# Latent attention with a low-rank branch on 8 cores: U laid out rank-major, the output stage's first loads placed in the last head, four accumulators

## The chip, the cores and the metric

The kernel runs on all 8 cores of one Trainium2 chip. Each core computes 1024 of the 8192 output rows (four cores for each of the two batch entries), with the keys and values of its whole batch entry, and no data pass between the cores. The metric is the device time of one execution in microseconds (us), on the slowest core. Engines: PE is TensorE (PEld its weight loads), ACT ScalarE, DVE VectorE, POOL GpSimd, SP SyncE. POOL and SP only issue DMA transfers in the stretch at issue.

## What is computed

```
xn = layernorm(x)                                    # x: 2 x 4096 x 4096
q  = rmsnorm(xn @ w_qa) @ w_qb                       # 32 heads of 128 + 64 (rotary)
kv = xn @ w_kva                                      # 512 + 64 (rotary, shared by heads)
k_nope, v = heads of rmsnorm(kv[:512]) @ w_kvb       # 32 heads of 128 + 128
out = softmax(q k^T / sqrt(192)) v                   # per head, all 4096 keys
y  = x + out @ w_o                                   # w_o: 4096 x 4096
       + xn @ ((U * S) @ V^T)^T                      # rank 1024; U, V: 4096 x 1024
```

## The kernel before

The work of a core goes in three stages. In the first, to about 700 us, it projects all 4096 tokens to the compressed keys (k_cnT) and its own 1024 tokens to the compressed queries (q_cnT) and to h1sT = S * (xn @ V) transposed, the 1024-rank rows of the low-rank branch; k_cnT, q_cnT and h1sT stay in on-chip memory. In the second it goes through the 32 heads, in a loop from h = -1 to 31 of 32 steps each: step i computes the scores of head h for 512 queries and 256 keys, scores(), the exponential on ACT (into PT), and the P·V product, av(), one step behind; between them PE makes keys, queries and values of head h+1. In the last head (h = 31) there is no next head, so PE has scores and P·V alone. VectorE adds up the rows of PT (row_sum), sum_rows() adds them over partitions, ACT makes the reciprocal (recip), and head_out() writes half a head to oTs (v_o counts halves). SP stores each finished head to oT_st in device memory.

The third stage makes the output. It has 8 blocks j of 512 output columns and in each 8 units tc of 128 tokens. A unit n is 32 matmuls over the heads (L1038: a head's 128 rows of tokens against a slice of w_o) and 8 over the rank (L1043: h1sT against uT), 40 in all, into one accumulator of 128 x 512, out_ps; VectorE adds the residual xres and writes stage (L620), SP stores it. All of this is order written out by hand: each engine has one program, with waits on semaphores.

What stands around the change:

- attention_done() (L196) waits for t_l, s_rl and v_o of all 32 heads; PE, VectorE, POOL and SP call it before the output stage.
- POOL (gpsimd_program): loads with a cast from float32 to bfloat16. After the weights of head 31 it waits in attention_done(), then issues per block w_o (L360: 4 MB, rows of 512 columns) and U (L365: 1 MB, 512 output rows of 1024). From j = 2 on, w_o waits until block j-2 is done; u_tmp has one buffer and waits for the transposes.
- SP (sync_program): the store of head h-1 (L254), then from t_v complete the loads of heads 0 to 27 in seven transfers of 1 MB (L268), after the last head its store and the load of the last four (L271, L274), then per unit xres (L283) and the store (L286).
- PE (tensor_program): behind the last av() and sum_rows(), per block 32 transposes of U by matmuls with the identity (L1024) into two buffers, trps4, which VectorE copies to uT (L612); then the units. out_ps has two buffers, and unit n waits for the add of unit n-2.

Of the kernel before, what the change touches and what calls it, by code (L numbers as in the profile page):

```python
# [30 lines left out]
def build_program():  # L31
    nc = bass.Bass("TRN2", target_bir_lowering=False)

    def din(name, shape):
        return nc.dram_tensor(name, list(shape), F32, kind="ExternalInput").ap()
# [8 lines left out]
    w_kvb = din("w_kvb", (KVR, NH * KW))  # L44
    w_o = din("w_o", (NH * VD, D))
    U = din("U", (D, RANK))
    Sv = din("Sv", (RANK,))
# [9 lines left out]
    with ExitStack() as top:  # L57
# [78 lines left out]


        oTk = at("oTk", [128, 16 * TO], BF16, 2.53125)
        oTr = at("oTr", [128, 4 * TO], BF16, 38.53125)
        oTq = at("oTq", [128, 12 * TO], BF16, 46.53125)  # L140
        wo_buf = [at(f"wo{i}", [128, NH * 512], BF16, 90.53125 + 32 * i) for i in range(2)]
        u_tmp = at("u_tmp", [128, 4 * RANK], BF16, 154.53125)
        uT = [at(f"uT{i}", [128, RC * 512], BF16, 162.53125 + 8 * i) for i in range(2)]
        xres = [at(f"xres{i}", [128, 512], F32, 178.53125 + 2 * i) for i in range(2)]
        stage = [at(f"stage{i}", [128, 512], F32, 182.53125 + 2 * i) for i in range(2)]

# [5 lines left out]
        ssq_ps = s_ps[0]  # L152
        out_ps, trps4 = f_ps, av_ps

# [34 lines left out]
        d_wo = [sem(f"d_wo{i}") for i in range(2)]  # L189
        d_u = sem("d_u")  # L190
        d_xr = [sem(f"d_xr{i}") for i in range(2)]
        d_out = [sem(f"d_out{i}") for i in range(2)]
        t_ut, v_ut, t_out, v_out = sem("t_ut"), sem("v_ut"), sem("t_out"), sem("v_out")


        def attention_done(e):  # L196
            e.wait_ge(t_l, NH * NQC)
            e.wait_ge(s_rl, NH * NQC)
            e.wait_ge(v_o, NH * NQC)

# [35 lines left out]


        def sync_program(e):
            e.dma_start(out=ident_f32[:], in_=ident[:, :]).then_inc(d_c32, 16)
# [22 lines left out]
            e.wait_ge(t_qn, NH * 2)  # L262
            for k in range(7):
                hl = 4 * k + 3
                e.wait_ge(d_os[0], 16 * (hl // 2 + 1))
                e.wait_ge(d_os[1], 16 * (hl // 2 + 1))
                dst = oTk[:, 4 * k * TO:(4 * k + 4) * TO] if k < 4 else oTq[:, (4 * k - 16) * TO:(4 * k - 12) * TO]
                e.dma_start(out=dst.rearrange("p (c n) -> p c n", c=4),  # L268
                            in_=oT_st[4 * k:4 * k + 4, :, :].rearrange("c p n -> p c n")).then_inc(d_ot[k], 16)
            e.wait_ge(v_o, 2 * NH)  # L270
            e.dma_start(out=oT_st[NH - 1, :, :], in_=oTs[1][:]).then_inc(d_os[1], 16)  # L271
            e.wait_ge(d_os[0], 16 * NH // 2)
            e.wait_ge(d_os[1], 16 * NH // 2)
            e.dma_start(out=oTr[:].rearrange("p (c n) -> p c n", c=4),  # L274
                        in_=oT_st[28:32, :, :].rearrange("c p n -> p c n")).then_inc(d_ot[7], 16)
            attention_done(e)
            for j in range(NJ):
                for tc in range(TSO):
                    n = j * TSO + tc
                    pb = n % 2  # L280
                    if n >= 2:
                        e.wait_ge(v_out, n - 1)
                    e.dma_start(out=xres[pb][:], in_=x[tc * 128:(tc + 1) * 128, j * 512:(j + 1) * 512]  # L283
                                ).then_inc(d_xr[pb], 16)
                    e.wait_ge(v_out, n + 1)
                    e.dma_start(out=out[tc * 128:(tc + 1) * 128, j * 512:(j + 1) * 512],  # L286
                                in_=stage[pb][:]).then_inc(d_out[pb], 16)
            for pb in range(2):
# [3 lines left out]
        def gpsimd_program(e):  # L292
# [51 lines left out]
            for t in range(1, NH):  # L344
# [5 lines left out]
                if t % 2 == 0:  # L350
# [3 lines left out]
                    rotary_weights(k)  # L354
            attention_done(e)
            for j in range(NJ):
                wb = j % 2
                if j >= 2:
                    e.wait_ge(t_out, (j - 1) * TSO)
                e.dma_start(out=wo_buf[wb][:].rearrange("p (c m) -> p c m", c=NH),  # L360
                            in_=w_o[:, j * 512:(j + 1) * 512].rearrange("(c p) m -> p c m", p=128)
                            ).then_inc(d_wo[wb], 16)
                if j >= 1:
                    e.wait_ge(t_ut, j * RC)
                e.dma_start(out=u_tmp[:].rearrange("p (c m) -> p c m", c=4),  # L365
                            in_=U[j * 512:(j + 1) * 512, :].rearrange("(c p) m -> p c m", p=128)
                            ).then_inc(d_u, 16)

        def vector_program(e):
# [233 lines left out]


            attention_done(e)
            for j in range(NJ):
                wb = j % 2
                for rb in range(RC):
                    e.wait_ge(t_ut, j * RC + rb + 1)
                    if rb == 0 and j >= 2:  # L610
                        e.wait_ge(t_out, (j - 1) * TSO)
                    e.tensor_copy(uT[wb][:, rb * 512:(rb + 1) * 512], trps4[rb % 2][:]).then_inc(v_ut, 1)  # L612
                for tc in range(TSO):
                    n = j * TSO + tc
                    pb = n % 2
                    e.wait_ge(t_out, n + 1)
                    e.wait_ge(d_xr[pb], 16 * (n // 2 + 1))
                    if n >= 2:
                        e.wait_ge(d_out[pb], 16 * (n // 2))
                    e.tensor_tensor(stage[pb][:], out_ps[pb][:], xres[pb][:], ALU.add).then_inc(v_out, 1)  # L620

# [106 lines left out]
        def tensor_program(e):  # L728
# [158 lines left out]
            for h in range(-1, NH):  # L887
                t = h + 1
                w = t % 2
                for i in range(NST):  # L890
# [110 lines left out]
                    if h >= 0:  # L1001
# [7 lines left out]
                        if h * NST + i >= 1:  # L1009
                            av(h * NST + i - 1)  # L1010
            av(NH * NST - 1)
            sum_rows(2 * NH - 1)


            attention_done(e)
            for j in range(NJ):
                wb = j % 2
                e.wait_ge(d_u, 16 * (j + 1))
                for rb in range(RC):
                    n = j * RC + rb  # L1020
                    if n >= 2:
                        e.wait_ge(v_ut, n - 1)
                    for c4 in range(4):
                        i = e.matmul(trps4[rb % 2][:, c4 * 128:(c4 + 1) * 128],  # L1024
                                     u_tmp[:, c4 * RANK + rb * 128:c4 * RANK + rb * 128 + 128], ident_bf[:],
                                     start=(c4 == 0), stop=(c4 == 3), skip_group_check=True)
                    i.then_inc(t_ut, 1)
                e.wait_ge(d_wo[wb], 16 * (j // 2 + 1))
                for tc in range(TSO):
                    n = j * TSO + tc  # L1030
                    pb = n % 2
                    if n >= 2:
                        e.wait_ge(v_out, n - 1)
                    for c in range(NH):
                        if n == 0 and c % 4 == 0:
                            e.wait_ge(d_ot[c // 4], 16)
                        oT, cc = (oTk, c) if c < 16 else (oTq, c - 16) if c < 28 else (oTr, c - 28)
                        e.matmul(out_ps[pb][:], oT[:, cc * TO + tc * 128:cc * TO + tc * 128 + 128],  # L1038
                                 wo_buf[wb][:, c * 512:(c + 1) * 512], start=(c == 0), stop=False)
                    if tc == 0:  # L1040
                        e.wait_ge(v_ut, (j + 1) * RC)
                    for rc in range(RC):
                        i = e.matmul(out_ps[pb][:], h1sT[:, rc * TO + tc * 128:rc * TO + tc * 128 + 128],  # L1043
                                     uT[wb][:, rc * 512:(rc + 1) * 512], start=False, stop=(rc == RC - 1))
                    i.then_inc(t_out, 1)

# [50 lines left out]


# [28 lines left out]
```

## Time and profile before

| what | value |
|---|---|
| three timed runs | 3482.06, 3657.84 (median), 3844.96 us |
| profiled execution, its own time | 3478.57 us |
| span of its slowest core, core 0 | 3477.0 us |
| spans of the eight cores | 3470.3 to 3477.0 us |
| mean granted TensorE clock | 0.984 to 0.986 |
| PE matmul busy | 3323.0 us, 96% of the span |
| output stage, first w_o matmul to end of span | 2871.0 to 3477.0 us |

A granted clock of 1.00 is 2.4 GHz, 0.50 is 1.2 GHz. In a timeline each row is one instruction or a run of like ones: start, duration, engine, line, operation, output <- inputs, count, and in brackets the idle time of the engine ahead of it and what ended it. A row of a DMA issue gives the time of issuing, not that of the transfer. In the slices a digit is the busy share in tenths.

### The profile page before, as it was taken

The numbers are of one execution on the slowest core, as the hardware profiler recorded it, in microseconds if no ns is written. First come the engines' busy times: TensorE is split into PE (matmuls) and PEld (weight loads), VectorE is DVE, ScalarE is ACT, GpSimd is POOL, SyncE is SP. The second block draws the span as 40 slices with busy tenths as digits, with TensorE's granted clock in tenths as the row PEclk, the third lists the DMA queues.
The fourth block names the chain that finished last, engine by engine and source line by source line (L and its number), as shares of the span: only waits on it lengthen the run. The fifth ranks groups of instructions, "written<-read, shape, count | busy, mean of one in ns | idle before, by whom it ended". The sixth has DMA issues, their size and how long they took to land.

```text
span 3477.0 us, 59362 instructions; the slowest of 8 cores (3470.3 to 3477.0 us)
## 1 busy us (share of the span) xinstructions
PE 3323.0 (96%) x20820; PEld 1766.6 (51%) x21145; DVE 1739.6 (50%) x2229; ACT 1583.2 (46%) x2004; POOL 144.5 (4%) x180
## 2 busy tenths in 40 slices
PE   5999999999999999999999999999999939999999
PEld 4888544445555555555455455455455414444444
DVE  2444512166666666666676666666666631111111
ACT  0111100176676776777677677776766720000000
POOL 1000000000000000000000000000000000000000
PEclk9999999999999999999999999999999969999999
DMA  9965154121021021022012012111210175666551
GB/s 155 156 113 88 37 85 79 23 24 19 13 28 19 13 29 19 12 23 26 12 19 30 12 19 26 16 19 15 27 19 13 41 145 112 130 134 130 117 115 58
DMA packets 199131, 188.85 MB, mean 54 GB/s; under 512 B 107200, under 2 KB 162752, under 8 KB 194368
## 3 DMA queue, kind: packets, MB, share of 16 engines
q0 software_dynamic: 166144, 130.17, 27.3%
q1 hardware_dynamic: 32704, 54.88, 5.0%
q8 instruction: 182, 2.98, 0.3%
q14 instruction: 101, 0.83, 0.1%
HBM read 285.81 MB, written 25.17 MB: 89 GB/s over the span
## 4 chain that ended last, share of the span: by engine, by line
PE 89%; DVE 4%; issue 3%; DMA 3%; ACT 1%; POOL 0%; another core or an unknown queue 0%; DVEq 0%; ACTq 0%; POOLq 0%
PE fps L1038 13%; PE avps L878 12%; PE sps L862 12%; PE sps L861 11%; PE fps L796 8%; PE fps L911 6%; PE fps L954 6%; PE fps L922 5%; PE sps L739 3%; PE sps L738 3%; PE fps L1043 3%; PE fps L935 2%; DVE acc L520 2%; PE fps L740 2%; DMA X<-xb 1%
## 5 line engine op out<-in xcount | busy, mean ns | idle before, releaser
L724 ACT ACTIVATE PT<-sps 128x1024 bf16<-128x1024 f32 x1024 | 1048.3, 1024 | 586.3 <-PE sps L862 510.1
L520 DVE TENSOR_TENSOR acc<-acc,PT 128x1024 f32<-128x1024 f32 x896 | 1097.2, 1225 | 433.4 <-ACT PT L724 418.8
L862 PE MATMUL sps<-qropeM,ropeP 65*128 65x512 bf16 x2048 | 778.3, 380 | 2.1
L861 PE MATMUL sps<-qnopeT,knopeT 128*128 128x512 bf16 x2010 | 761.5, 379 | 0.2
L878 PE MATMUL avps<-PT,V1h 128*128 128x512 bf16 x1922 | 581.0, 378 | 18.2 <-ACT PT L724 6.0
L954 PEld LDWEIGHTS fps<-wkvb,k_cnT 128*128 128x128 bf16 x4096 | 270.9, 97 | 121.2 <-issue 0.7
L738 PE MATMUL sps<-w_kva_bf,X 128*128 128x290 bf16 x1024 | 295.3, 288 | 37.0 <-DMA X<-xb 30.5
L862 PEld LDWEIGHTS sps<-qropeM,ropeP 65*128 65x128 bf16 x2048 | 199.8, 98 | 245.1
L861 PEld LDWEIGHTS sps<-qnopeT,knopeT 128*128 128x128 bf16 x2048 | 200.5, 98 | 242.4 <-issue 0.2
L954 PE MATMUL fps<-wkvb,k_cnT 128*128 128x128 bf16 x4096 | 310.8, 219 | 0.6 <-ACT V1h L716 0.6
L620 DVE TENSOR_TENSOR stage<-fps,xres 128x512 f32<-128x512 f32 x64 | 44.3, 692 | 520.6 <-PE fps L1043 353.6
L739 PE MATMUL sps<-w_kva_bf,X 128*128 128x290 bf16 x1024 | 297.8, 291 | 0.0
L796 PE MATMUL fps<-X,wcol 128*128 128x512 bf16 x1280 | 282.7, 381 | 0.6
L911 PE MATMUL fps<-k_cnT,wkvb 128*128 128x512 bf16 x995 | 256.0, 378 | 1.4 <-ACT knopeT L692 0.4
L1038 PE MATMUL fps<-wo,oTk 128*128 128x512 bf16 x992 | 237.0, 391 | 3.0 <-issue 1.8
L740 PE MATMUL fps<-X 128*128 128x128 bf16 x1024 | 224.1, 219 | 0.0
L878 PEld LDWEIGHTS avps<-PT,V1h 128*128 128x128 bf16 x2048 | 159.8, 97 | 106.4 <-issue 35.1
L796 PEld LDWEIGHTS fps<-X,wcol 128*128 128x128 bf16 x1280 | 125.8, 98 | 151.8 <-issue 2.7
L692 ACT ACTIVATE knopeT<-fps 128x512 bf16<-128x512 f32 x256 | 152.3, 595 | 104.9 <-PE fps L911 104.9
L922 PE MATMUL fps<-q_cnT,wqn 128*128 128x512 bf16 x751 | 183.2, 378 | 0.2
L1038 PE MATMUL fps<-wo,oTq 128*128 128x512 bf16 x752 | 175.4, 379 | 0.8
L1038 PEld LDWEIGHTS fps<-wo,oTk 128*128 128x128 bf16 x1024 | 103.2, 101 | 127.5 <-issue 15.2
(131 smaller groups left out, 2559.5 us busy)
## 6 DMA issues: line engine op xcount, KB each, us to landing
wo<-w_o POOLq DMA_DIRECT2D x8, 4096.0 KB, 36.2
X<-xb POOLq DMA_DIRECT2D x15, 2048.0 KB, 21.2
wcol<-wcols POOLq DMA_DIRECT2D x20, 1024.0 KB, 7.9
xres<-x SPq DMA_DIRECT2D x64, 256.0 KB, 2.9
out<-stage SPq DMA_DIRECT2D x64, 256.0 KB, 2.0
wqn<-w_qb POOLq DMA_DIRECT2D x32, 384.0 KB, 7.3
wkvb<-w_kvb POOLq DMA_DIRECT2D x32, 256.0 KB, 4.4
oT_st<-oTs SPq DMA_DIRECT2D x32, 256.0 KB, 2.7
```

Of the source, the lines that this page charges most:

```text
L520: e.tensor_tensor(a[:], a[:], PT[g % 4][:], ALU.add).then_inc(v_add, 1)
L724: e.activation(PT[g % 4][:], s_ps[g % 2][:], AF.Exp, scale=SCALE).then_inc(s_exp, 1)
L738: e.matmul(kv_ps[i2][:, 0:KVH], xs, w_kva_bf[:, w:w + KVH], start=first, stop=last)
L739: e.matmul(kv_ps[i2][:, 512:512 + KVH], xs, w_kva_bf[:, w + KVH:w + KVP], start=first, stop=last)
L796: i = e.matmul(qu_ps[n % 2][:], w[:, c * 128:(c + 1) * 128], Xv[:, 2 * hf:2 * hf + 2, c, :], start=(c == 0), stop=(c == DC - 1), skip_grou ...
L861: e.matmul(o, knopeT[h % 2][:, k:k + 128], qnopeT[h % 2][:, q], start=True, stop=False)
L862: i = e.matmul(o, ropeP[:, k:k + 128], qropeM[h % 2][:, q], start=False, stop=True)
L878: i = e.matmul(av_ps[qc][:], V1h[h % 2][:, k:k + 128], PT[g % 4][:, u * 512:u * 512 + 512], start=(p == 0 and u == 0), stop=(p == 15 and u ...
L911: m = e.matmul(f_ps[i % 2][:], wkvb[w][:, c * KW:c * KW + ND], k_cnT[:, c * TB + i * 512:c * TB + i * 512 + 512], start=(c == 0), stop=(c ...
L922: m = e.matmul(f_ps[n][:], wqn[w][:, c * ND:c * ND + ND], q_cnT[:, c * TO + n * 512:c * TO + n * 512 + 512], start=(c == 0), stop=(c == QR ...
L954: m = e.matmul(f_ps[n % 2][:, slot * 128:(slot + 1) * 128], k_cnT[:, c * TB + ts * 128:c * TB + ts * 128 + 128], wkvb[w][:, c * KW + ND:c ...
L1038: e.matmul(out_ps[pb][:], oT[:, cc * TO + tc * 128:cc * TO + tc * 128 + 128], wo_buf[wb][:, c * 512:(c + 1) * 512], start=(c == 0), stop=F ...
```

## The change

- U arrives transposed, rank-major, as eight blocks (128 partitions x 8 x 512), and w_o as eight blocks (128 partitions x 32 x 512) that lie whole in memory; so a partition's part of a block is one run. The 32 transposes and 8 copies per block are gone; U is loaded straight into uT, with two buffers.
- attention_done() is gone. POOL issues the first U block right after the weights of head 31, and the first w_o block, in four transfers with a semaphore each, when the values of head 31 are made (t_v) and head 30's P·V products are done (t_av). The second blocks wait for the last P·V product and the last row sum (t_av, v_ls).
- SP loads heads 0 to 11 (oTq) in the loop's pass h = 30, when the last query projection is done (t_qn); heads 12 to 27 (oTk) when t_v is complete, then heads 28 and 29 (oTc). Heads 30 and 31 aren't stored any more: PE reads them from oTs.
- out_ps has four buffers, halves of the two score buffers. xres of unit n is issued before the store of unit n-1.
- PE makes the first 16 matmuls of unit 0 ahead of the last av(), the rest of unit 0 behind it, and then the last sum_rows(). The second half of head 31 is wanted in unit 4.

```diff
-        oTk = at("oTk", [128, 16 * TO], BF16, 2.53125)
-        oTr = at("oTr", [128, 4 * TO], BF16, 38.53125)
         oTq = at("oTq", [128, 12 * TO], BF16, 46.53125)
-        wo_buf = [at(f"wo{i}", [128, NH * 512], BF16, 90.53125 + 32 * i) for i in range(2)]
-        u_tmp = at("u_tmp", [128, 4 * RANK], BF16, 154.53125)
-        uT = [at(f"uT{i}", [128, RC * 512], BF16, 162.53125 + 8 * i) for i in range(2)]
+        oTk = at("oTk", [128, 16 * TO], BF16, 2.53125)
+        oTc = at("oTc", [128, 2 * TO], BF16, 34.53125)
+        wo_buf = [at("wo0", [128, NH * 512], BF16, 154.53125), at("wo1", [128, NH * 512], BF16, 90.53125)]
+        uT = [at("uT0", [128, RC * 512], BF16, 186.53125), at("uT1", [128, RC * 512], BF16, 122.53125)]
...
-        out_ps, trps4 = f_ps, av_ps
+        out_ps = [s_ps[k // 2][:, (k % 2) * 512:(k % 2) * 512 + 512] for k in range(4)]
...
         def sync_program(e):
...
-                if h >= 1:
+                if 1 <= h < NH - 1:
                     e.wait_ge(v_o, 2 * h)
                     e.dma_start(out=oT_st[h - 1, :, :], in_=oTs[(h - 1) % 2][:]).then_inc(d_os[(h - 1) % 2], 16)
...
+                if h == NH - 2:
+                    e.wait_ge(t_qn, NH * 2)
+                    for k in range(3):
+                        heads_stored(e, 4 * k + 4)
+                        e.dma_start(out=oTq[:, 4 * k * TO:(4 * k + 4) * TO].rearrange("p (c n) -> p c n", c=4),
+                                    in_=oT_st[4 * k:4 * k + 4, :, :].rearrange("c p n -> p c n")).then_inc(d_ot[k], 16)
             e.wait_ge(t_v, NH * 8)
...
+            for k in range(3, 7):
+                heads_stored(e, 4 * k + 4)
+                e.dma_start(out=oTk[:, (4 * k - 12) * TO:(4 * k - 8) * TO].rearrange("p (c n) -> p c n", c=4),
                             in_=oT_st[4 * k:4 * k + 4, :, :].rearrange("c p n -> p c n")).then_inc(d_ot[k], 16)
...
+            e.wait_ge(v_rot, NH // 2)
+            heads_stored(e, 30)
+            e.dma_start(out=oTc[:].rearrange("p (c n) -> p c n", c=2),
+                        in_=oT_st[28:30, :, :].rearrange("c p n -> p c n")).then_inc(d_ot[7], 16)
+            e.wait_ge(v_row, 2 * NH)
...
+                    if n >= 1:
+                        store(e, n - 1)
+            store(e, NJ * TSO - 1)
...
         def gpsimd_program(e):
...
-            attention_done(e)
-            for j in range(NJ):
+            e.dma_start(out=uT[0][:], in_=uT_in[0, :, :]).then_inc(d_u[0], 16)
+            e.wait_ge(t_v, NH * 8)
+            e.wait_ge(t_av, (NH - 1) * NST)
+            for k in range(4):
+                c = slice(8 * k * 512, (8 * k + 8) * 512)
+                e.dma_start(out=wo_buf[0][:, c], in_=w_o[0, :, c]).then_inc(d_wo0[k], 16)
+            for j in range(1, NJ):
                 wb = j % 2
-                if j >= 2:
+                if j == 1:
+                    e.wait_ge(t_av, NH * NST)
+                    e.wait_ge(v_ls, 2 * NH)
+                else:
                     e.wait_ge(t_out, (j - 1) * TSO)
...
+                e.dma_start(out=wo_buf[wb][:], in_=w_o[j, :, :]).then_inc(d_wo[wb], 16)
+                e.dma_start(out=uT[wb][:], in_=uT_in[j, :, :]).then_inc(d_u[wb], 16)
...
         def tensor_program(e):
...
+            e.wait_ge(s_exp, NH * NST - 1)
+            heads_part(0, 0, 16)
             av(NH * NST - 1)
+            heads_part(0, 16, NH)
+            ffn_part(0).then_inc(t_out, 1)
             sum_rows(2 * NH - 1)
-            attention_done(e)
...
+            for n in range(1, NJ * TSO):
+                j = n // TSO
+                if n == 2:
+                    e.wait_ge(s_exp, NH * NST)
+                if n >= 4:
+                    e.wait_ge(v_out, n - 3)
+                if n % TSO == 0:
+                    e.wait_ge(d_wo[j % 2], 16 * ((j + 1) // 2))
+                heads_part(n, 0, NH)
+                ffn_part(n).then_inc(t_out, 1)
```

The new functions: heads_part(n, c0, c1) makes the head matmuls c0 to c1 of unit n, and in unit 0 waits at each fourth head for its load (d_ot), at each eighth for its quarter of w_o (d_wo0) and at head 30 for v_o; ffn_part(n) makes the 8 rank matmuls and waits for the block's U (d_u); heads_stored(e, n) waits until n heads are stored; store(e, n) waits for the add of unit n and issues its store.

## Rows read from the trace of the kernel before

**Rows 1.** The page: busy time, and two lines of the 40 slices.
```profile
PE 3323.0 (96%) x20820; PEld 1766.6 (51%) x21145; DVE 1739.6 (50%) x2229; ACT 1583.2 (46%) x2004; POOL 144.5 (4%) x180
...
PE   5999999999999999999999999999999939999999
...
PEclk9999999999999999999999999999999969999999
```

**Rows 2.** Waits, 2780 to 3477 us: us in total, times, longest.
```profile
PE avps L1024 <- DMA u_tmp<-U: 49.3, 1, 49.3
...
PE avps L1024 <- DVE uT L612: 17.5, 39, 1.2
```

**Rows 3.** Timeline of the handover, 2811 to 2872 us.
```profile
2811.63 0.59 PE L878 MATMUL avps<-PT,V1h 128*128 128x512 bf16 x2
...
2815.23 0.46 PE L885 MATMUL fps<-lsum,ones_bf 128*128 128x512 bf16 x1 [1.70 <-DVE lsum L526]
...
2817.38 0.69 DVE L535 TENSOR_TENSOR oTs<-avps,rl 128x512 bf16<-128x512 f32 x1 [2.30 <-ACT rl L674]
...
2818.63 1.68 POOL L360 DMA_DIRECT2D wo<-w_o  x1 [186.31 <-DVE oTs L535]
...
2864.98 1.01 PE L1024 MATMUL avps<-ident_bf,u_tmp 128*128 128x128 bf16 x8 [49.30 <-DMA u_tmp<-U]
...
2870.97 1.49 PE L1038 MATMUL fps<-wo,oTk 128*128 128x512 bf16 x3 [0.22 <-issue]
```

**Rows 4.** Windows, core 0: length, busy us by engine, granted clock, DMA share, GB/s.
```profile
1000.00:2700.00 1700.00, 1676.10 (x10711) 868.22 (x10914) 1142.22 (x1145) 1209.34 (x1461) 68.65 (x74) 1.00 0.16 19
2769.00:2812.00 43.00, 40.57 (x174) 15.36 (x175) 35.45 (x31) 31.15 (x32) 0.00 (x0) 1.00 0.54 178
2820.00:2860.00 40.00, 0.00 (x0) 0.00 (x0) 0.00 (x0) 0.00 (x0) 2.75 (x3) 0.50 1.04 160
...
2950.00:2980.00 30.00, 29.89 (x138) 13.62 (x139) 2.07 (x3) 0.00 (x0) 0.00 (x0) 1.00 1.13 187
```

**Rows 5.** Timeline of the first block boundary.
```profile
2946.94 4.18 PE L1038 MATMUL fps<-wo,oTk 128*128 128x512 bf16 x15 [0.22 <-issue]
...
2956.14 3.62 PE L1038 MATMUL fps<-wo,oTk 128*128 128x512 bf16 x15
```

**Rows 6.** Timeline of VectorE: two of the first block's eight adds.
```profile
2906.91 0.69 DVE L620 TENSOR_TENSOR stage<-fps,xres 128x512 f32<-128x512 f32 x1 [7.77 <-PE fps L1043]
...
2941.45 0.69 DVE L620 TENSOR_TENSOR stage<-fps,xres 128x512 f32<-128x512 f32 x1 [7.94 <-PE fps L1043]
```

**Rows 7.** Timeline of POOL: w_o issues of blocks 2 and 7.
```profile
2941.95 1.68 POOL L360 DMA_DIRECT2D wo<-w_o  x1 [69.89 <-PE fps L1043]
...
3321.59 1.69 POOL L360 DMA_DIRECT2D wo<-w_o  x1 [69.16 <-PE fps L1043]
```

**Rows 8.** Timeline of the end.
```profile
3471.82 1.89 PE L1043 MATMUL fps<-uT,h1sT 128*128 128x512 bf16 x8
3473.96 0.69 DVE L620 TENSOR_TENSOR stage<-fps,xres 128x512 f32<-128x512 f32 x1 [7.94 <-PE fps L1043]
```

**Rows 9.** Timeline where the last head begins: head 30's last P·V, SP's first head loads.
```profile
2764.84 0.59 PE L878 MATMUL avps<-PT,V1h 128*128 128x512 bf16 x2
...
2770.31 3.06 SPq L268 DMA_DIRECT2D oTk<-oT_st  x4
```

**Rows 10.** Line L268 (issue times in ns, starts; landings), then L360's (w_o) landings.
```profile
L268 SPq DMA_DIRECT2D oTq<-oT_st x3: 1126/2886/5864, 2773.5 to 2777.8; - x3
...
DMA to landing us min/median/max: 7.2/15.5/18.9
...
DMA to landing us min/median/max: 35.2/36.2/70.9
```

**Rows 11.** Line L320 (issue times in ns); issue list of the page (KB, us to landing).
```profile
L320 POOL DMA_DIRECT2D wqn<-w_qb x32: 1017/1037/1046, 455.7 to 2631.3; - x32
...
wcol<-wcols POOLq DMA_DIRECT2D x20, 1024.0 KB, 7.9
```

More of the change, by code:

```diff
@@ L44, in build_program @@
     w_kvb = din("w_kvb", (KVR, NH * KW))
-    w_o = din("w_o", (NH * VD, D))
-    U = din("U", (D, RANK))
+    w_o = din("w_o", (NJ, 128, NH * 512))
+    uT_in = din("uT", (NJ, 128, RC * 512))
     Sv = din("Sv", (RANK,))
@@ L135, in build_program @@
         oTs = [at(f"oTs{i}", [128, TO], BF16, 194.53125 + 2 * i) for i in range(2)]
+        oTq = at("oTq", [128, 12 * TO], BF16, 46.53125)
         oTk = at("oTk", [128, 16 * TO], BF16, 2.53125)
-        oTr = at("oTr", [128, 4 * TO], BF16, 38.53125)
-        oTq = at("oTq", [128, 12 * TO], BF16, 46.53125)
-        wo_buf = [at(f"wo{i}", [128, NH * 512], BF16, 90.53125 + 32 * i) for i in range(2)]
-        u_tmp = at("u_tmp", [128, 4 * RANK], BF16, 154.53125)
-        uT = [at(f"uT{i}", [128, RC * 512], BF16, 162.53125 + 8 * i) for i in range(2)]
-        xres = [at(f"xres{i}", [128, 512], F32, 178.53125 + 2 * i) for i in range(2)]
-        stage = [at(f"stage{i}", [128, 512], F32, 182.53125 + 2 * i) for i in range(2)]
+        oTc = at("oTc", [128, 2 * TO], BF16, 34.53125)
+        wo_buf = [at("wo0", [128, NH * 512], BF16, 154.53125), at("wo1", [128, NH * 512], BF16, 90.53125)]
+        uT = [at("uT0", [128, RC * 512], BF16, 186.53125), at("uT1", [128, RC * 512], BF16, 122.53125)]
+        xres = [at(f"xres{i}", [128, 512], F32, 130.53125 + 2 * i) for i in range(2)]
+        stage = [at(f"stage{i}", [128, 512], F32, 134.53125 + 2 * i) for i in range(2)]
         s_ps = [E(nc.psum_tensor(f"sps{i}", [128, 1024], F32)) for i in range(2)]
@@ L189, in build_program @@
         d_wo = [sem(f"d_wo{i}") for i in range(2)]
-        d_u = sem("d_u")
+        d_wo0 = [sem(f"d_wo0_{i}") for i in range(4)]
+        d_u = [sem(f"d_u{i}") for i in range(2)]
         d_xr = [sem(f"d_xr{i}") for i in range(2)]
         d_out = [sem(f"d_out{i}") for i in range(2)]
[L193 to L199, printed above, removed]
+        t_out, v_out = sem("t_out"), sem("v_out")
         NST = 32
@@ L235, in build_program, with heads_stored, store @@
         Xv = X[:].rearrange("p (s c n) -> p s c n", s=NSLOT, c=DC)
+        def heads_stored(e, n):
+            e.wait_ge(d_os[0], 16 * (n // 2))
+            e.wait_ge(d_os[1], 16 * (n // 2))
+        def store(e, n):
+            j, tc, pb = n // TSO, n % TSO, n % 2
+            e.wait_ge(v_out, n + 1)
+            e.dma_start(out=out[tc * 128:(tc + 1) * 128, j * 512:(j + 1) * 512], in_=stage[pb][:]
+                        ).then_inc(d_out[pb], 16)
         def sync_program(e):
@@ L259, in sync_program @@
                     e.dma_start(out=qropeM[0][0:64, :], in_=qrot[0:64, :]).then_inc(d_qra, 16)
-            e.wait_ge(t_v, NH * 8)
[L262 to L268, printed above, removed]
-                            in_=oT_st[4 * k:4 * k + 4, :, :].rearrange("c p n -> p c n")).then_inc(d_ot[k], 16)
[L270 to L275, printed above, removed]
-            attention_done(e)
+                if h == NH - 2:
[4 more added lines that the diff above has]
+                                    in_=oT_st[4 * k:4 * k + 4, :, :].rearrange("c p n -> p c n")).then_inc(d_ot[k], 16)
+            e.wait_ge(t_v, NH * 8)
+            for k in range(3, 7):
+                heads_stored(e, 4 * k + 4)
+                e.dma_start(out=oTk[:, (4 * k - 12) * TO:(4 * k - 8) * TO].rearrange("p (c n) -> p c n", c=4),
+                            in_=oT_st[4 * k:4 * k + 4, :, :].rearrange("c p n -> p c n")).then_inc(d_ot[k], 16)
+            e.wait_ge(v_rot, NH // 2)
[3 more added lines that the diff above has]
+            e.wait_ge(v_row, 2 * NH)
             for j in range(NJ):
@@ L602, in vector_program @@
             head_out(2 * NH - 1)
[L605 to L620, printed above, removed]
+            for n in range(NJ * TSO):
+                pb = n % 2
+                e.wait_ge(t_out, n + 1)
+                e.wait_ge(d_xr[pb], 16 * (n // 2 + 1))
+                if n >= 2:
+                    e.wait_ge(d_out[pb], 16 * (n // 2))
+                e.tensor_tensor(stage[pb][:], out_ps[n % 4], xres[pb][:], ALU.add).then_inc(v_out, 1)
         def scalar_program(e):
@@ L1010, in tensor_program, with head_tokens, heads_part @@
                             av(h * NST + i - 1)
+            def head_tokens(c, tc):
+                src, k = (oTq, c) if c < 12 else (oTk, c - 12) if c < 28 else (oTc, c - 28) if c < 30 else (oTs[c - 30], 0)
+                return src[:, k * TO + tc * 128:k * TO + tc * 128 + 128]
+            def heads_part(n, c0, c1):
+                j, tc = n // TSO, n % TSO
+                for c in range(c0, c1):
+                    if n == 0:
+                        if c < 28 and c % 4 == 0:
+                            e.wait_ge(d_ot[c // 4], 16)
+                        if c == 28:
+                            e.wait_ge(d_ot[7], 16)
+                        if c % 8 == 0:
+                            e.wait_ge(d_wo0[c // 8], 16)
+                        if c == 30:
+                            e.wait_ge(v_o, 2 * NH - 1)
+                    if n == 4 and c == 30:
+                        e.wait_ge(v_o, 2 * NH)
+                    e.matmul(out_ps[n % 4], head_tokens(c, tc), wo_buf[j % 2][:, c * 512:(c + 1) * 512],
+                             start=(c == 0), stop=False)
@@ new lines, in ffn_part @@
+            def ffn_part(n):
+                j, tc = n // TSO, n % TSO
+                if tc == 0:
+                    e.wait_ge(d_u[j % 2], 16 * (j // 2 + 1))
+                for rc in range(RC):
+                    i = e.matmul(out_ps[n % 4], h1sT[:, rc * TO + tc * 128:rc * TO + tc * 128 + 128],
+                                 uT[j % 2][:, rc * 512:(rc + 1) * 512], start=False, stop=(rc == RC - 1))
+                return i
+            e.wait_ge(s_exp, NH * NST - 1)
+            heads_part(0, 0, 16)
@@ L1011, in tensor_program @@
             av(NH * NST - 1)
+            heads_part(0, 16, NH)
+            ffn_part(0).then_inc(t_out, 1)
             sum_rows(2 * NH - 1)
[L1015 to L1045, printed above, removed]
@@ L1096, in by_partition, with column_blocks @@
     return np.ascontiguousarray(w.reshape(-1, 128, w.shape[1]).transpose(1, 0, 2)).reshape(128, -1)
+def column_blocks(w):
+    return np.stack([by_partition(w[:, j * 512:(j + 1) * 512]) for j in range(NJ)])
 def kernel(L0_attn_hidden_states, L0_attn_w_qa, L0_attn_g_qa, L0_attn_w_qb,
@@ L1111 @@
         "w_kvb": np.ascontiguousarray(L0_attn_w_kvb, dtype=np.float32),
-        "w_o": np.ascontiguousarray(L0_attn_w_o, dtype=np.float32),
-        "U": np.ascontiguousarray(L0_ffn_U, dtype=np.float32),
+        "w_o": column_blocks(np.asarray(L0_attn_w_o, dtype=np.float32)),
+        "uT": column_blocks(np.asarray(L0_ffn_U, dtype=np.float32).T),
         "Sv": np.ascontiguousarray(L0_ffn_S, dtype=np.float32),
```

11 lines of the change are left out of this document (removed).

## The prediction, made before the changed kernel ran

> **What bounds the kernel now.** I read the page first: matmuls of TensorE (PE) cover 96% of the span, so only PE's pauses and slow stretches can be taken away [rows 1]. The slices show where they are: one, late in the span, has a matmul digit of 3 and a granted clock of six tenths [rows 1]. The list of waits over the last fifth names two for PE: one of 49.3 us for the load of U, and 39 short ones, 17.5 us together, for VectorE's copies of transposed U [rows 2]. The timeline of the handover shows the first. The last P·V matmuls and the last row sum are thin work, VectorE writes the last head at 2817.38, and only then does POOL issue the first w_o and U blocks, since attention_done() holds every engine until v_o is complete; the first transpose starts at 2864.98, the first output matmul at 2870.97 [rows 3]. The windows show no PE instruction from 2820 to 2860, at a granted clock of 0.50, that is 1.2 GHz of 2.4 [rows 4]. The timeline of a block boundary shows the second: transposes in step with copies fill the time from the last unit's matmuls to 2946.94, where the next block begins, and its first unit takes 9.2 us, until 2956.14 [rows 5].
>
> Inside a block nothing is late. An output unit is 32 head matmuls and 8 U matmuls; the adds of one block, of which I show the fourth and the eighth, lie (2941.45 − 2906.91)/4 = 8.635 us apart [rows 6]: 0.216 us a matmul, at a granted clock of 1.00 [rows 4]. The floor of the stage is 64 × 8.635 = 552.6 us.
>
> **The change part by part.**
>
> *Handover.* The last matmuls ahead of the gap that stay in place are the P·V pair at 2811.63 [rows 3]; at 0.216 us each PE is free at 2812.06. The new order puts 16 output matmuls there at once: their accumulator is half of a score buffer, whose last reader is the exponential that this same pair has already waited for. Before, the first output matmul came at 2870.97, 58.91 us later. The last P·V pair (0.43) and the last row sum (0.22) move into the stream, so the gain is 58.91 − 0.65 = 58.3 us, if the data are there.
>
> *Boundaries.* The 256 transposes, their copies and waits go, since U arrives rank-major. POOL issues the w_o blocks 2 to 7 when block j−2 is finished, so six issues, of which I show the first and the last, mark block ends: (3321.59 − 2941.95)/5 = 75.93 us a block [rows 7], against 8 × 8.635 = 69.08. That is 6.85 us for each of seven boundaries, 47.9 us, slow first units included. Taken straight, the stage lasts from 2870.97 [rows 3] to the end of the last U matmuls, 3471.82 + 1.89 = 3473.71 [rows 8]: 602.7 us, 50.1 over the floor. The two differ by 2.2 us, part of it the slow first unit behind the handover. I take 50.1.
>
> *Data for the first unit.* This step decides. Three of the seven head loads (3 MB) move ahead into the head before the last, under matmuls. That leaves 4 + 0.5 MB on SP's queue in the last head, and now the first w_o block, 4 MB, on POOL's. POOL's new waits are met by the P·V pair at 2764.84 [rows 9], so it issues at about 2765.5; SP, which no longer stores head 30, is there earlier than its 2770.31 of before [rows 9]. PE wants half of w_o at 2812.1, the third quarter, behind the P·V pair, at 2812.1 + 16 × 0.216 + 0.43 = 2816.0, the last at 2817.7. Head loads: the last of seven was issued at 2777.8 and none took over 18.9 us to land [rows 10], so 7 MB took at most 2796.7 − 2770.3 = 26.4 us, and 4.5 MB take 17. w_o: median landing 36.2 us, with x and out beside it [rows 10]. If neither slowed the other, w_o is there at 2801.7; if they simply add, at 2818.7, one microsecond past the need. At the 160 GB/s of the stretch with little but POOL's loads [rows 4] its 4.2 MB take 26 us, and even the sum ends at 2809. I take no stall. The bounds: none, and, with the worst w_o landing of all (70.9 us, behind another block and U [rows 10]), 2836.4 − 2817.7 = 18.7 us.
>
> A rule speaks against loads of POOL's queue under the last head. POOL's weight loads amid 31 heads of the same VectorE adds took 1017 to 1046 ns to issue, hardly any spread [rows 11]. The Trainium skill (SBUF — State Buffer, "SBUF: two separate sides") says that while VectorE runs an operation that takes the port pair it shares with GpSimd, GpSimd can't write descriptors, and the DMA engines starve. With VectorE busy 35.45 of 43 us here [rows 4], that could make w_o land at 2801.7 + 35.5 = 2837 and the kernel 3389; the spread of the issues says that it doesn't bite.
>
> *What is queued behind PE's new waits.* A late quarter of w_o would hold the last P·V pair or the row sum, and with these POOL's second block, ScalarE's ln and exp and VectorE's last head. That head is wanted only in unit 4, 34.5 us behind unit 0, and is written 2.8 us after the row sum starts [rows 3]. On VectorE the first add is queued behind it, with three accumulators to spare.
>
> *Steady state.* POOL loads 4 + 1 MB a block. w_o landed in 36.2 us; a quarter as much again makes 45, within 69. The second block is issued at about 2816 and wanted at 2882. xres now leaves one unit ahead and four accumulators replace two; PE's waits name neither [rows 2], so both gain and cost nothing.
>
> *Tail.* Unchanged: the last add and store follow the last matmul, 3477.0 − 3473.71 = 3.3 us [rows 8].
>
> *Sum.* 58.3 + 50.1 = 108.4. The span becomes 3477.0 − 108.4 = 3368.6; the profiled execution reads 1.6 us over its span, so 3478.57 − 108.4 = **3370.2**, a ratio of 0.969. The median of the three runs shown, 3657.84, is 5% above that execution, their lowest, 3482.06, beside it; the forecast is for executions like these two.
>
> **The rivals.**
>
> *The first w_o block is late.* For it: simple addition of the loads ends at the deadline. Against: the 160 GB/s. Price 3 to 18.7 us, plus about 1 for a unit at a lower clock: 3374 to 3390, middle 3382.
>
> *Supply sets the pace at the boundaries.* The layouts of w_o and U are new, so their rate is unseen. If a block with U took 75 us (beyond the worst w_o's 70.9), each boundary from the third block on would wait 75 − 69 = 6 us, and 6 × 6 = 36 us come back: 3406. Against: column loads of an earlier stage, whole rows per partition as the new blocks are, landed 1 MB in 7.9 us [rows 11], 5 MB in 40.
>
> *The clock gives the gain back: the slower side.* The stage becomes 553 us of matmuls without a pause, on eight cores. At 1.2 GHz each microsecond of work costs one more, so if a fifth of the stage (108.4 of 552.6) ran at 0.50 the gain is gone; from a mean granted clock of 552.6/(552.6 + 108.4) = 0.836 down the kernel is slower. With a quarter of it at 0.50: 138 us back, 3508. Against: 1.00 over 1700 us of heads with PE 98.6% busy, and 1.00 in 30 us of dense output matmuls with the DMA engines full [rows 4]. The Trainium skill (TensorE: Matmul & The Clock Gate, "Seeing it yourself") names a current limit that takes a die to 13/16 of the clock while its cores run dense matmuls together; by it the stage would take 680 us and the kernel 3498. No window here shows such a level in dense work.
>
> **How the numbers follow.** Forecast (no stall, or hardly any) 0.82, first block late 0.10, supply 0.04, clock 0.04. The likeliest case spans 3363 to 3376: cores differ by 7 us in span, and a stall under 6 fits. The range runs from 3360 to 3392, the late block included. A measurement of this kernel tells about 2% from no change: below 3409 is faster. Of the clock's 0.04, half is slower by over 2% and half within; a supply worse than priced is within 2%, 0.01. Faster 0.95, same 0.03, slower 0.02.
>
> **What would show it.** Right: output matmuls from about 2812, granted clock 1.00 across the handover, adds 8.63 us apart through every block boundary, w_o's quarters landed by 2817, the end at 3369. Wrong: a PE wait for wo or oTk in unit 0; a wait for w_o at unit 8, 16 and so on; a granted clock below 1.00 in the output stage; matmuls of the last head farther apart than before while the four w_o loads run.

## The result, and the profile after

| | before | changed |
|---|---|---|
| profiled execution, its own time | 3478.57 us | 3368.89 us |
| span of its slowest core | 3477.0 us (core 0) | 3367.4 us (core 4) |
| spans of the eight cores | 3470.3 to 3477.0 us | 3362.7 to 3367.4 us |
| runs shown with the result | 3482.00, 3482.06, 3657.84, 3844.96 us | 3368.45, 3368.89, 3589.39, 3884.73 us |
| their median | 3569.95 us | 3479.14 us |

The ratio changed to before is **0.967**, 95% interval 0.963 to 0.972; the forecast was 0.969. The median of the four, 3479.14 us, is outside the forecast range of 3360 to 3392: in two of them cores 4 to 7 had mean granted clocks of 0.92 to 0.93 and 0.84 and took 3577 to 3588 and 3876 to 3883 us, beside cores 0 to 3 at 3362 to 3366, and executions of that kind are among those of before too, so the ratio is of the others.

The page of the changed kernel has neither the matmul digit of 3 nor the clock digit of 6 that [rows 1] have:

```profile
PE 3287.0 (98%) x20568; PEld 1746.1 (52%) x20889; DVE 1698.5 (50%) x2165; ACT 1582.0 (47%) x2004; POOL 135.1 (4%) x183
...
PE   5999999999999999999999999999999999999999
...
PEclk9999999999999999999999999999999999999999
```

The timeline of PE at the handover, core 4, against [rows 3]: the P·V pair, 16 output matmuls, the last P·V pair, the rest of unit 0, the last row sum, unit 1; no brackets, so no idle time.

```profile
2810.26 0.59 PE L878 MATMUL avps<-PT,V1h 128*128 128x512 bf16 x2
2810.69 2.75 PE L1032 MATMUL sps<-wo,oTq 128*128 128x512 bf16 x11
2813.28 1.03 PE L1032 MATMUL sps<-wo,oTk 128*128 128x512 bf16 x4
2814.14 0.59 PE L878 MATMUL avps<-PT,V1h 128*128 128x512 bf16 x2
...
2819.75 0.38 PE L885 MATMUL fps<-lsum,ones_bf 128*128 128x512 bf16 x1
2819.97 2.75 PE L1032 MATMUL sps<-wo,oTq 128*128 128x512 bf16 x12
```

The timeline of POOL, w_o issues of blocks 3 and 7, against [rows 7]: (3226.44 − 2950.17)/4 = 69.07 us a block, the 8 × 8.63 of bare matmuls, where it was 75.93.

```profile
2950.17 0.53 POOL L374 DMA_DIRECT2D wo<-w_o  x1 [68.00 <-PE sps L1040]
...
3226.44 0.54 POOL L374 DMA_DIRECT2D wo<-w_o  x1 [68.00 <-PE sps L1040]
```

One window over the whole stage, columns as in [rows 4]: granted clock 1.00 with the DMA engines 60% busy.

```profile
2812.00:3362.00 550.00, 547.31 (x2499) 249.37 (x2549) 45.72 (x66) 1.23 (x2) 7.48 (x14) 1.00 0.60 127
```

So far as forecast. One thing is not: VectorE's adds don't run 8.63 us apart. Its timeline in block 1, against [rows 6]:

```profile
2889.44 0.69 DVE L620 TENSOR_TENSOR stage<-sps,xres 128x512 f32<-128x512 f32 x1 [7.94 <-PE sps L1040]
2917.98 0.69 DVE L620 TENSOR_TENSOR stage<-sps,xres 128x512 f32<-128x512 f32 x1 [27.85 <-DMA xres<-x]
2920.01 0.69 DVE L620 TENSOR_TENSOR stage<-sps,xres 128x512 f32<-128x512 f32 x1 [1.34 <-DMA xres<-x]
2924.07 0.69 DVE L620 TENSOR_TENSOR stage<-sps,xres 128x512 f32<-128x512 f32 x1 [3.36 <-DMA xres<-x]
```

VectorE waits 27.85 us for a 256 KB transfer of xres where it otherwise waits 7.94 us for a unit, so the transfer is some 20 us late, and the adds of the next units come late behind it. PE doesn't notice: unit 13, which takes the accumulator of the late unit 9, begins at 2923.57, 5 us behind the end of that add (2917.98 + 0.69). Four accumulators are just enough. By line, xres landed so, where before it had been 2.6/2.9/14.7:

```profile
DMA to landing us min/median/max: 2.8/3.8/36.7
```

### The profile page after: what moved, and what is told of

The parts are those of the page before. It is cut to its first block, busy times and chain, and to the rows that moved or that the text cites. A ratio compares the mean times of both kernels' runs of the same rounds, so it can differ in the third digit from the quotient of the medians.

```text
span 3367.4 us, 58641 instructions; the slowest of 8 cores (3362.7 to 3367.4 us)
## 1 busy us (share of the span) xinstructions
PE 3287.0 (98%) x20568; PEld 1746.1 (52%) x20889; DVE 1698.5 (50%) x2165; ACT 1582.0 (47%) x2004; POOL 135.1 (4%) x183
## 4 chain that ended last, share of the span: by engine, by line
PE 91%; DVE 4%; issue 3%; DMA 1%; ACT 1%; POOL 0%; another core or an unknown queue 0%; DVEq 0%; ACTq 0%; POOLq 0%
PE sps L1032 13%; PE avps L878 12%; PE sps L862 12%; PE sps L861 12%; PE fps L796 8%; PE fps L911 6%; PE fps L954 6%; PE fps L922 5%; PE sps L739 3%; PE sps L738 3%; PE sps L1040 3%; PE fps L935 2%; DVE acc L529 2%; PE fps L740 2%; DMA X<-xb 1%
## 5 line engine op out<-in xcount | busy, mean ns | idle before, releaser
L620 DVE TENSOR_TENSOR stage<-sps,xres 128x512 f32<-128x512 f32 x64 | 44.3, 692 | 498.3 <-PE sps L1040 277.1
L1032 PE MATMUL sps<-wo,oTk 128*128 128x512 bf16 x998 | 230.2, 379 | 1.4
L1032 PE MATMUL sps<-wo,oTq 128*128 128x512 bf16 x755 | 175.5, 379 | 0.7
L911 PEld LDWEIGHTS fps<-k_cnT,wkvb 128*128 128x128 bf16 x1024 | 98.7, 97 | 124.4 <-issue 3.2
## 6 DMA issues: line engine op xcount, KB each, us to landing
wo<-w_o POOLq DMA_DIRECT2D x7, 4096.0 KB, 30.4
```

The lines of the kernel that those rows point to most:

```text
L911: m = e.matmul(f_ps[i % 2][:], wkvb[w][:, c * KW:c * KW + ND], k_cnT[:, c * TB + i * 512:c * TB + i * 512 + 512], start=(c == 0), stop=(c ...
L1032: e.matmul(out_ps[n % 4], head_tokens(c, tc), wo_buf[j % 2][:, c * 512:(c + 1) * 512], start=(c == 0), stop=False)
```

## The experiments

Two questions: what hides the late xres, and by how much the handover's data beat their need. The times are of the profiled execution where no other is named. A run without a ratio is a single execution; where a ratio is given, the executions of the edited kernel that it rests on lie within 4 us of each other, so a few microseconds between single runs tell nothing.

### The boundaries: rank-major U by itself

```diff
-                for rb in range(RC):      # PE, per block: 32 transposes; VectorE: 8 copies
-                    ...
+                e.dma_start(out=uT[wb][:], in_=uT_in[j, :, :]).then_inc(d_u[wb], 16)   # POOL
```

> One part of the change alone: the kernel before, with U laid out rank-major and loaded straight into uT, no transposes and no copies; barrier, late loads and two accumulators stay. By the prediction's boundary term seven boundaries of 6.85 us go (47.9 us), and of the handover the 6.0 us of transposes between 2864.98 and 2870.97: 3478.6 - 54 = 3425 us, adds 8.63 us apart through the block boundaries. If instead the transposes were cover for the w_o load (rival: supply), PE waits at the boundaries and the time stays above 3450.

3461.9 us, ratio 0.992 (0.984 to 1.001): some 17 us, not 54, and with this interval no difference that can be told. Its cores lie far apart, from 3421.3 to 3460.4 us in span. The list of waits of the slowest:

```profile
DVE stage L609 <- DMA xres<-x: 273.3, 27, 14.5
...
PE fps L1017 <- DMA wo<-w_o: 43.1, 1, 43.1
PE fps L1017 <- DVE stage L609: 32.4, 9, 5.3
```

and two of POOL's w_o issues, (3316.41 − 3010.10)/4 = 76.6 us a block, as long as with the transposes:

```profile
3010.10 1.69 POOL L359 DMA_DIRECT2D wo<-w_o  x1 [75.20 <-PE fps L1022]
...
3316.41 1.69 POOL L359 DMA_DIRECT2D wo<-w_o  x1 [73.34 <-PE fps L1022]
```

The transposes are gone, and PE waits for adds that wait for xres. Those waits, 32.4 us, are not all of the 7 × (76.6 − 69.07) = 53 us that the boundaries cost: PE also runs slower behind them, with a granted clock of 0.95 to 0.98 in windows of 70 to 80 us between 2940 and 3320. In the next run xres of unit n is issued ahead of the store of unit n−1, the rest is the same:

```diff
-                    e.wait_ge(v_out, n + 1)
-                    e.dma_start(out=out[...], in_=stage[pb][:]).then_inc(d_out[pb], 16)
+                    if n >= 1:
+                        store(e, n - 1)
+            store(e, NJ * TSO - 1)
```

> Two parts of the change alone on the kernel before: rank-major U and xres a unit ahead; barrier, late loads, w_o in rows and two accumulators stay. If the order of xres was what gave the boundaries' gain back in the run with rank-major U alone, blocks are now 69.1 us apart and 47.9 us are gone, with 9 or 10 of the handover: 3418 to 3425 us. If not: 3455 to 3460 us again.

3420.8 us, no PE wait for adds, all VectorE's waits for PE. A block takes (3278.58 − 3002.40)/4 = 69.05 us:

```profile
DVE stage L615 <- PE fps L1028: 555.5, 64, 55.1
...
3002.40 1.69 POOL L365 DMA_DIRECT2D wo<-w_o  x1 [66.91 <-PE fps L1028]
...
3278.58 1.69 POOL L365 DMA_DIRECT2D wo<-w_o  x1 [67.02 <-PE fps L1028]
```

So the boundaries' gain needs two edits of the change, not one: U without transposes, and xres a unit ahead. xres ahead with the transposes kept was not run.

### Layout, accumulators and order

The changed kernel with two accumulators:

```diff
-                if n >= 4:
-                    e.wait_ge(v_out, n - 3)
+                if n >= 2:
+                    e.wait_ge(v_out, n - 1)
```

> The changed kernel, with unit n waiting for the add of unit n-2 again instead of n-4, as with two accumulators; nothing else. Theory A (the prediction's): the accumulators gain and cost nothing: 3369 us. Theory B: in the changed trace the xres transfers issued beside a w_o block land up to 36.7 us late and VectorE's add of the block's second unit waits 28 us; with two accumulators PE then waits about 12 us in each of seven blocks (block 1: unit 11 would start at 2906, add 9 is done at 2918.7) and 6 us in block 0: about 90 us, 3460 us.

3461.2 us, ratio 0.995 (0.993 to 0.997): all but 17 of the 110 us are gone. The waits, and PE's timeline in block 1, where unit 11 waits for add 9:

```profile
DVE stage L620 <- DMA xres<-x: 192.1, 13, 29.0
...
PE sps L1032 <- DVE stage L620: 80.8, 7, 13.5
```

```profile
2910.88 1.89 PE L1040 MATMUL sps<-uT,h1sT 128*128 128x512 bf16 x8
2926.31 4.10 PE L1032 MATMUL sps<-wo,oTq 128*128 128x512 bf16 x12 [13.53 <-DVE stage L620]
```

Next the layout: w_o in rows as before, four accumulators (the four loads of the first block are changed likewise, not shown).

```diff
-                e.dma_start(out=wo_buf[wb][:], in_=w_o[j, :, :]).then_inc(d_wo[wb], 16)
+                e.dma_start(out=wo_buf[wb][:].rearrange("p (c m) -> p c m", c=NH),
+                            in_=w_o[:, j * 512:(j + 1) * 512].rearrange("(c p) m -> p c m", p=128)
+                            ).then_inc(d_wo[wb], 16)
```

> The changed kernel with w_o in its old layout: rows of 512 columns (2 KB runs) instead of one 64 KB run a partition; four accumulators, all else as changed. Theory B says that the long runs hold the DMA engines against SP's short xres and store transfers: here VectorE's waits for xres fall from 28 us to 12 or less each, w_o lands in about 36 us instead of 30, and the time stays at 3369 us, because four accumulators cover both. Rival: the layout is what lets the first block land in time; then unit 0 waits for w_o, 5 to 10 us, 3375 to 3380.

3369.3 us. Not one wait of VectorE for xres is left; the adds of block 1 lie 8.63 us apart. The first of the two views below is VectorE's timeline, the second the landings of xres by line; w_o's median landing rose from 30.4 to 41.3 us (36 was foretold), which nothing waits for. So in the finished kernel the long runs gain nothing that can be told:

```profile
2889.78 0.69 DVE L624 TENSOR_TENSOR stage<-sps,xres 128x512 f32<-128x512 f32 x1 [7.94 <-PE sps L1044]
2898.41 0.69 DVE L624 TENSOR_TENSOR stage<-sps,xres 128x512 f32<-128x512 f32 x1 [7.94 <-PE sps L1044]
```

```profile
DMA to landing us min/median/max: 2.7/7.0/24.1
```

What the layout alters for the DMA engines shows in the packets of POOL's queue on the two pages, the changed kernel's first (packets, MB, share):

```profile
q0 software_dynamic: 131760, 130.17, 27.4%
...
q0 software_dynamic: 163120, 130.17, 27.8%
```

The bytes are the same, the packets 31,360 fewer. That is what one packet a run gives: 8 × 4096 packets of 2 KB in rows, and 7 × 128 of 64 KB and 4 × 128 of 16 KB with the long runs.

With rows and two accumulators together:

> Both at once: old w_o layout and two accumulators in the changed kernel. Theory B: the starving came with the layout, so with short runs two accumulators suffice as they did before the change: 3369 to 3375 us. Theory C: it came with the boundaries' pauses, in which x and the stores had the DMA engines to themselves; then this is as slow as two accumulators with the new layout, about 3460 us.

3369.7 us, ratio 0.968 (0.966 to 0.970). PE's list has no wait for adds, and VectorE waits for PE alone:

```profile
DVE stage L624 <- PE sps L1044: 498.3, 63, 8.3
```

So, with xres ahead, it is the layout that makes the accumulators necessary. The order of xres and store, with long runs and four accumulators:

```diff
-                    if n >= 1:
-                        store(e, n - 1)
-            store(e, NJ * TSO - 1)
+                    store(e, n)
```

> The changed kernel with SP's old order: xres of unit n issued behind the store of unit n-1, not a unit ahead; long w_o runs and four accumulators stay. Then xres of a block's first unit is issued beside the w_o block and lands about 28 us later, so the add of that unit comes at about 2918 and unit 12, which needs its accumulator at 2915, waits 3 to 4 us, in each of seven blocks: 3390 to 3397 us. If the order is worth nothing with four accumulators (the prediction's), 3369 us.

3396.2 us on the slowest core (cores 3374.6 to 3394.6 us in span), with this PE wait in unit 12, and five more, 20.8 us together:

```profile
2911.66 1.89 PE L1038 MATMUL sps<-uT,h1sT 128*128 128x512 bf16 x8
...
2918.89 5.28 PE L1030 MATMUL sps<-wo,oTq 128*128 128x512 bf16 x12 [5.34 <-DVE stage L618]
```

Behind the wait the 12 matmuls take 5.28 us where they took 2.75: the granted clock was 0.50 from 2919 to 2924 and 1.00 from 2929 on. So a wait costs more than its length, here and in the runs above in which PE waits for adds.

All three undone at once, and the layout alone on the kernel before (the edit of w_o's load above, turned round):

> The changed kernel with all three buffer changes undone: w_o in rows, two accumulators, xres behind the store; no transposes, early loads. Rank-major U alone gave 76 to 77 us a block, because VectorE waits 13 to 14 us for xres; two accumulators with xres ahead showed no such wait. So the order is the difference, and this one has again 75 to 77 us a block: 3410 to 3425 us. If U's early loads or the barrier made the difference, 3369 us.

> One part of the change alone: the kernel before, with w_o as blocks of 64 KB runs; transposes, barrier, two accumulators and the old order of xres and store stay. Theory B (long runs starve xres): xres of a block's first unit, issued beside the w_o block, lands about 28 us later, unit 2 of the block waits 8 to 10 us for the add, seven times: 3535 to 3550 us. Theory A (layout only makes the load faster): w_o lands in 30 us instead of 36, the time is 3475 to 3479 us.

3419.5 us, with 35.9 us of PE waiting for adds; and 3540.0 and 3541.0 us in two runs, slower than before, though w_o's median landing fell from 36.2 to 29.7 us. There xres took up to 43.7 us to land:

```profile
DVE stage L618 <- DMA xres<-x: 201.7, 14, 27.0
```

| w_o | accumulators | xres | us |
|---|---|---|---|
| long runs | 4 | ahead | 3368.9 (the change) |
| rows | 4 | ahead | 3369.3 |
| rows | 2 | ahead | 3369.7 |
| long runs | 2 | ahead | 3461.2 |
| long runs | 4 | behind the store | 3396.2 |
| rows | 2 | behind the store | 3419.5 |

Theory B stands: every time in the table came into the range recorded for it or within 2 us of it, and so did the layout alone. It is not the whole: with rows, xres behind the store costs 50 us beside two accumulators, so long runs are not the only thing that makes xres late. Rows with four accumulators and xres behind the store were not run. That w_o's layout decides is shown; that it is by the length of its packets, and not by the order of its addresses, is argued, and how the DMA engines share their time between long and short packets was not tried.

### The handover

The first w_o block issued when the last head ends:

```diff
-            e.wait_ge(t_av, (NH - 1) * NST)
+            e.wait_ge(t_av, NH * NST - 1)
```

> The changed kernel with the first w_o block issued at the end of the last head (t_av one short of complete) instead of at its start; uT and the head outputs still early, no barrier. The prediction says that the early load removes PE's wait for w_o: here unit 0 takes the four quarters as they land, the last some 30 us after its issue at about 2810, so PE loses about 24 us and 1 or 2 to a lower clock: 3393 to 3396 us, with waits on wo in unit 0 alone. Rival: the barrier and the U load in front were the real wait, w_o's landing little: under 3380.

3396.1 us, 27 more than the change, as foretold. PE takes the quarters as they land:

```profile
2811.10 0.59 PE L878 MATMUL avps<-PT,V1h 128*128 128x512 bf16 x2
2822.04 2.72 PE L1032 MATMUL sps<-wo,oTq 128*128 128x512 bf16 x6 [10.35 <-DMA wo<-w_o]
...
2828.32 1.62 PE L1032 MATMUL sps<-wo,oTq 128*128 128x512 bf16 x4 [2.85 <-DMA wo<-w_o]
...
2841.87 1.51 PE L1032 MATMUL sps<-wo,oTk 128*128 128x512 bf16 x4 [2.65 <-DMA wo<-w_o]
```

All seven head loads in the last head:

```diff
-                if h == NH - 2:
-                    e.wait_ge(t_qn, NH * 2)
-                    ...
             e.wait_ge(t_v, NH * 8)
+            e.wait_ge(t_qn, NH * 2)
+            ...
```

> The changed kernel with all seven head loads issued in the last head, as before the change; 3 MB more for the DMA engines in those 48 us. In the changed trace they are busy until about 2806 and the last quarter of w_o is wanted at 2817; 3 MB at about 200 GB/s are 16 us, so the data come up to 5 us after the need: 3369 to 3374 us. If the early move of these loads was what made the first unit start in time (the prediction's step), a wait of some microseconds for wo, oTk or oTc shows in unit 0; if it was cover not needed, none.

3367.7 us, no wait in unit 0, though the DMA engines show a busy share of 0.99 through the last head and 1.06 in the first units. The wait of up to 5 us that was expected did not come:

```profile
2764.00:2812.00 48.00, 45.31 (x196) 17.51 (x197) 39.20 (x35) 33.98 (x35) 1.54 (x3) 1.00 0.99 235
...
2810.00:2820.00 10.00, 10.00 (x48) 4.51 (x46) 2.20 (x3) 0.99 (x3) 1.06 (x2) 1.00 1.06 275
```

Last the barrier: PE in its old order, with all loads early.

```diff
-            e.wait_ge(s_exp, NH * NST - 1)
-            heads_part(0, 0, 16)
             av(NH * NST - 1)
-            heads_part(0, 16, NH)
-            ffn_part(0).then_inc(t_out, 1)
             sum_rows(2 * NH - 1)
+            e.wait_ge(t_l, NH * NQC)
+            e.wait_ge(s_rl, NH * NQC)
+            e.wait_ge(v_o, NH * NQC)
+            heads_part(0, 0, NH)
+            ffn_part(0).then_inc(t_out, 1)
```

> The changed kernel with PE's order of before around the handover: last av(), last sum_rows(), then the wait for t_l, s_rl and v_o of all heads, then unit 0; all loads stay early. By the rows of before PE would wait from the end of the last P.V pairs to VectorE's last head, about 6.0 us, of which 0.65 is work that only moves: 5 to 6 us more, 3374 to 3375 us, and no wait for data. Rival: the pause drops the clock for a unit, 3378.

> The kernel with the barrier ahead of unit 0 and early loads once more. In its first look six cores took 3370 to 3375 us, and cores 0 and 1 took 3400, with a granted clock of 0.81 for some 140 us behind the pause. If that stretch belongs to the restart behind the barrier, some cores show it again and the time is near 3400; if it was chance, all cores take 3370 to 3375 us, the 5 to 6 us of pause that the rows of before give.

The first run took 3401.6 us: cores 2 to 7 took 3370.4 to 3375.1 us in span, cores 0 and 1 took 3400.1 and 3399.6, with a granted clock of 0.81 from 2830 to 2960, every matmul that much longer (window of core 1):

```profile
2830.00:2960.00 130.00, 130.00 (x496) 53.84 (x495) 8.30 (x12) 0.00 (x0) 1.06 (x2) 0.81 0.50 105
```

The second took 3379.0 us profiled and 3376.0 in another execution, all cores 3371.8 to 3377.5 in the first of these, ratio 0.970 (0.967 to 0.973), with no such stretch. PE's timeline of core 0 there: three waits, and a unit that begins at a lower clock, 8 matmuls in 3.62 us where they take 1.89:

```profile
2813.14 0.59 PE L878 MATMUL avps<-PT,V1h 128*128 128x512 bf16 x2 [0.71 <-ACT PT L724]
2815.43 0.38 PE L885 MATMUL fps<-lsum,ones_bf 128*128 128x512 bf16 x1 [1.69 <-DVE lsum L535]
2818.55 1.44 PE L1032 MATMUL sps<-wo,oTq 128*128 128x512 bf16 x3 [2.75 <-DVE oTs L544]
2820.21 3.62 PE L1032 MATMUL sps<-wo,oTq 128*128 128x512 bf16 x8 [0.22 <-issue]
```

So the barrier costs 7 to 10 us, more than the 5 to 6 that were expected, and fits the rival, a lower clock for a unit at 3378 us. The stretch at 0.81 was not tied to the barrier by these two runs.

## Why the prediction was right or wrong

*The stated time.* The step that failed is the clock. The sum ends with "the forecast is for executions like these two", which puts a lower granted clock at nothing although the times of before, with a median 5% above the lowest, stood beside it; and the clock rival priced a lower clock for the output stage alone, at a chance of 0.04. Of the four times of the changed kernel, 3589.39 us had mean granted clocks of 0.92 to 0.93 on cores 4 to 7 and 3884.73 us had 0.84, and so the median is 3479.14, 109 us over the forecast. No trace of these two was kept: where in them the clock was low, and why, stays open, and nothing shows that the change brings it about. The rest of the sum holds: 3370.2 stands beside 3368.45 and 3368.89, at a clock of 0.997 to 0.998.

*Handover, 58.3 us.* Right. PE starts output matmuls 0.43 us behind the start of the P·V pair. Of the parts, each undone by itself, the early w_o load is worth 27 us, the barrier on PE 7 to 10; the rest, some 21 to 24, was not taken apart: the transposes ahead of unit 0 are in it, 6.0 us by [rows 3], and perhaps the second w_o block, which was loaded beside the first. With rank-major U, xres ahead, and barrier and loads as before, 52 us of the 110 remain (3420.8 against 3368.9).

*Boundaries, 50.1 us.* The sum is right, its reason only half. The step "xres now leaves one unit ahead and four accumulators replace two; PE's waits name neither, so both gain and cost nothing" is false. With the transposes gone and the order of before, a block took 76.6 us again; in the changed kernel the order is worth 27 us on the slowest core and the accumulators 92, and with w_o in rows the accumulators are worth nothing. They had looked free because the kernel before had two things that the change takes away: pauses at the boundaries, and short runs in w_o's load. VectorE's waits for xres, 167.0 us, stand in the same list as [rows 2]; what they would do once PE had no pauses was the question to ask.

*Data for the first unit.* Right, with more room than thought. The last quarter of w_o landed 33.7 us after its issue at 2766.2, at 2799.9; the sums of the prediction were 2809 and 2818.7. The move of three head loads, which I held for part of the deciding step, is not needed: 3 MB more in the last head cost nothing in the one run without it.

*Loads under VectorE's work.* As the rows said: the four loads took 546 to 566 ns each to issue, with VectorE busy 39.20 of 48 us. The prediction worked out 3389 us from the rule of the Trainium skill (SBUF — State Buffer, "SBUF: two separate sides") on operations that take the shared port pair, and the trace has no such delay. Whether VectorE's adds are operations of that kind was not asked, so the rule itself is not tested here.

*Supply rival.* It looked at w_o's rate, which got better (30.4 us for 36.2), and not at what the better rate takes from others. No PE wait for w_o came at a boundary. The 3396 to 3461 us of the runs in which long runs lack a cover come from late xres, so that the rival's 3406 lies among them is chance.

*Clock rival.* In the profiled execution all eight cores were granted 1.00 through 550 us of matmuls. A stretch at a level between 1.2 and 2.4 GHz stands in one kept trace, on two cores of the first run with the barrier, and cost them about 26 us. The Trainium skill (TensorE: Matmul & The Clock Gate, "Seeing it yourself") names 13/16, 0.8125, and that stretch shows 0.81; but by its rule the gapless stage of the changed kernel should have fallen to it, and the profiled one didn't.

*The signs.* "Adds 8.63 us apart through every block boundary" did not come true, in a kernel that met the sum all the same: PE's units were 8.63 us apart, the adds weren't. An add shows a unit's end only while its other input is there.

## What to carry to other kernels

When a pause of the critical engine is removed, look for what used the pause: here the boundary's transposes had hidden late residual loads, and removing them alone gave almost nothing until the loads left a unit earlier. A layout that makes the big load faster can make the small loads beside it slower; judge it by the slowest landing on the other queue, not by its own, and ask whether anything waited for the big load at all. Ask of each buffer and prefetch which transfer it covers, and at which landing time it stops covering it.

## What the runs showed of the hardware that I had not expected

- A load of 4 MB in runs of 64 KB a partition landed in 30 us, in rows of 2 KB in 41 us beside the same neighbours, and the 256 KB transfers of another queue issued beside it took up to 36.7 us with the long runs, 24.1 with the rows; the median was better with the long runs, 3.8 against 7.0. The packet counts fit one packet a run, at 2, 16 and 64 KB.
- In the last head 4 MB of casting loads and 4.5 MB of plain ones land together in 43 us, and with 7.5 MB plain ones PE still doesn't wait.
- A granted clock of 0.81 for some 140 us on two cores of a die, while the other two stayed at 1.00.
